# Both chunks' statistics and centring a block ahead, with three places for x, one pair of o halves and one gate

## The diff under test

- x has six places in all (three for each chunk) instead of two for each; it is loaded up to three blocks ahead. One of the places is a half of `gate_odd`, which is used as a gate only in block 1; all other blocks use `gate_even`.
- The o halves are single: both chunks use one pair (the last chunk of all uses the b halves' place).
- `norm_stats` of both chunks of block i+1 come at the beginning of block i (in blocks 1 and 2 after `split_o`), their two `norm_scale` follow each other on POOL, and one pair of transfers carries the rows of both. Both `centre` calls stand before `gate_out(i - 1, 1, 1)`; before, that of chunk 1 stood near the block's end.
- `high_b(i + 1, 1, *)` on ACT goes from the end of `attention(i, 1)` into `attention(i, 0)`; `split_b(i + 1, 1, *)` on DVE comes directly behind `split_b(i + 1, 0, 1)`, before `gate_out(i, 0, 0)`.
- On POOL `add_out(i, 0, *)` goes from the end of block i to the beginning of block i+1; `sum_v_weights` goes from the beginning of block 2 into the attention of block 1; `norm_scale` of block 2 comes ahead of `sum_weights`.

```diff
-        xt = sb("xt", [P, 2, CHUNKS, C])
+        xt = sb("xt", [P, 4, C])
-        o_hi = sb("o_hi", [P, CHUNKS, PR, T], F16)
-        o_lo = sb("o_lo", [P, CHUNKS, PR, T], F16)
+        o_hi = sb("o_hi", [P, PR, T], F16)
+        o_lo = sb("o_lo", [P, PR, T], F16)
...
+        def gate_of(i):
+            return gate_odd if i == 1 else gate_even
...
 def attention(i, c):            # DVE
-                if more and c == 0 and i > 0:
-                    norm_stats(i + 1, 1)
...
                     if more and i > 0:
                         split_b(i + 1, 0, 1)
-                        centre(i + 1, 1)
-                    gate_out(i, 0, 0)
-                    if more and i > 0:
                         split_b(i + 1, 1, 0)
                         split_b(i + 1, 1, 1)
+                    gate_out(i, 0, 0)
...
             for i in range(NB):            # DVE
+                if 2 < i < NB - 1:
+                    norm_stats(i + 1, 0)
                 if i > 1:
                     low_part(i, "a22")
                     sum_y(i, "S1")
                     sum_y(i, "S3")
+                if 2 < i < NB - 1:
+                    norm_stats(i + 1, 1)
                 if i > 0:
                     output_scale(i - 1, 1)
...
                     split_o(i - 1, 1)
+                    if i in (1, 2):
+                        norm_stats(i + 1, 0)
+                        norm_stats(i + 1, 1)
...
                     if i + 1 < NB:
-                        norm_stats(i + 1, 0)
+                        centre(i + 1, 0)
+                        centre(i + 1, 1)
                     gate_out(i - 1, 1, 1)
-                    if i + 1 < NB:
-                        centre(i + 1, 0)
...
 def attention(i, c):            # ACT
                 if i > 1 and c == 0:
                     base_z(i)
                     take_v(i, 1)
+                    if more:
+                        high_b(i + 1, 1, 0)
+                        high_b(i + 1, 1, 1)
...
-                elif more and i > 0:
-                    high_b(i + 1, 1, 0)
-                    high_b(i + 1, 1, 1)
...
 def attention(i, c):            # POOL
+                if i == 1:
+                    for name in (("T1", "T2", "T4"), ("T3",))[c]:
+                        sum_v_weights(name)
                 if c == 1:
                     sum_squares(i, 0)
                 if not is_first(g) and not is_last(g):
                     decay_state(i, c)
...
-                    if more and i > 0:
-                        norm_scale(i + 1, 1)
...
-                    add_out(i, 0, 0)
-                    add_out(i, 0, 1)
+                        add_out(i, 0, 0)
+                        add_out(i, 0, 1)
...
             for i in range(NB):            # POOL
                 if i > 0:
+                    add_out(i - 1, 0, 0)
+                    add_out(i - 1, 0, 1)
                     output_scale(i - 1, 1)
+                    if i + 1 < NB:
+                        norm_scale(i + 1, 0)
+                        norm_scale(i + 1, 1)
                     if i == 1:
                         for name in ("T1", "T2", "T4", "T3"):
                             sum_weights(name)
-                    elif i == 2:
-                        for name in ("T1", "T2", "T4", "T3"):
-                            sum_v_weights(name)
                     add_out(i - 1, 1, 0)
-                    if i + 1 < NB:
-                        norm_scale(i + 1, 0)
                     add_out(i - 1, 1, 1)
...
             for i in range(1, NB):            # SP
+                store(i - 1, 0)
+                if 2 < i < NB - 1:
+                    spread_norm(i + 1)
                 if i + 1 < NB:
                     for c in range(CHUNKS):
                         load_turned(i + 1, c)
-                for c in range(CHUNKS):
-                    store(i - 1, c)
-                    if i + 1 < NB:
-                        spread_norm(i + 1, c)
+                if i < 3:
+                    spread_norm(i + 1)
+                store(i - 1, 1)
```

More of the change, by code:

```diff
@@ L110, in program @@
         SUMS = 3 * CPH * T + 4 * CPH * BANK // 4
-        assert ARENA + SQ + C + CHUNKS * C + C + CHUNKS * 2 * T + SUMS + CHUNKS * C == RAW * C
+        x_third = sb("x_third", [P, C])
+        assert ARENA + SQ + C + C + C + C + CHUNKS * 2 * T + SUMS + CHUNKS * C == RAW * C
         gate_odd = sb("gate_odd", [P, CHUNKS, C])
-        gates = (gate_even, gate_odd)
         q_t = arena[:, Q_OFF:K_OFF].rearrange("p (r t) -> p r t", r=PR)
@@ L184, in program @@
         s_tot, s_tot_ps, s_scale = sem("w_total"), sem("w_total_ps"), sem("w_scale")
-        s_x = [[sem(f"x_loaded{k}{c}") for c in range(CHUNKS)] for k in range(2)]
-        s_out = [[sem(f"out_stored{k}{c}") for c in range(CHUNKS)] for k in range(2)]
+        s_x = [sem(f"x_loaded{k}") for k in range(6)]
+        s_out = [sem(f"out_stored{k}") for k in range(6)]
         s_stats, s_lnvar, s_rms, s_rho, s_amp, s_beta = (
@@ L205, in program @@
         s_xt = [sem(f"x_turned_loaded{c}") for c in range(CHUNKS)]
-        s_norm_out = [sem(f"norm_stored{c}") for c in range(CHUNKS)]
-        s_norm_in = [sem(f"norm_rows_loaded{c}") for c in range(CHUNKS)]
+        s_norm_out, s_norm_in = sem("norm_stored"), sem("norm_rows_loaded")
         s_centred, s_yn = sem("y_centred"), sem("y_turned_made")
@@ L216, in chunk, with x_slot, x_tile, x_turn @@
             return i * CHUNKS + c
+        def x_slot(i, c):
+            if c == 1:
+                return 2 + i % 3
+            return i % 2 if i < 4 else (5, 0, 1)[(i - 4) % 3]
+        def x_tile(i, c):
+            k = x_slot(i, c)
+            return xt[:, k, :] if k < 4 else x_third[:, :] if k == 4 else gate_odd[:, 0, :]
+        def x_turn(i, c):
+            return sum(x_slot(k, c) == x_slot(i, c) for k in range(i))
+        def gate_of(i):
+            return gate_odd if i == 1 else gate_even
+        def gate_left(i):
+            return 0 if i == 2 else i - 1
+        def o_halves(i, c):
+            return (b_hi[:, :, 0:T], b_lo[:, :, 0:T]) if (i, c) == (NB - 1, 1) else (o_hi[:, :, :], o_lo[:, :, :])
         def is_first(g):
@@ L751, in project_out @@
                         spread_gamma(i, 1)
-                    for part in (o_hi, o_lo):
-                        ins = pe.matmul(ring[:, b, :], part[:, c, cb, :], proj_q[:, cb, cs],
-                                        start=(cb == 0 and part is o_hi), stop=(cb == NCB - 1 and part is o_lo))
+                    for k, part in enumerate(o_halves(i, c)):
+                        ins = pe.matmul(ring[:, b, :], part[:, cb, :], proj_q[:, cb, cs],
+                                        start=(cb == 0 and k == 0), stop=(cb == NCB - 1 and k == 1))
                 ins.then_inc(s_pr, 1)
@@ L765, in project_out_last @@
                             pe.wait_ge(s_olo, chunk(i, c) + 2)
-                        for part in (o_hi, o_lo):
-                            ins = pe.matmul(ring[:, b, 0:cs.stop - cs.start], part[:, c, cb, :], proj_q[:, cb, cs],
-                                            start=(cb == 0 and part is o_hi), stop=(cb == NCB - 1 and part is o_lo))
+                        for k, part in enumerate(o_halves(i, c)):
+                            ins = pe.matmul(ring[:, b, 0:cs.stop - cs.start], part[:, cb, :], proj_q[:, cb, cs],
+                                            start=(cb == 0 and k == 0), stop=(cb == NCB - 1 and k == 1))
                     ins.then_inc(s_pr, 1)
@@ L957, in norm_stats @@
                 k = ln[:, (i % 2) * CHUNKS + c, :]
-                src = xt[:, i % 2, c, :]
-                dve.wait_ge(s_x[i % 2][c], DMA * (i // 2 + 1))
+                src = x_tile(i, c)
+                dve.wait_ge(s_x[x_slot(i, c)], DMA * (x_turn(i, c) + 1))
                 for half in range(HALF):
@@ L987, in centre @@
                 to = y_turned[c]
-                rows = [norm_rows[:, c, :, k].unsqueeze(1).to_broadcast([P, NCB, T]) for k in range(2)]
+                rows = [norm_rows[:, :, c, k].unsqueeze(1).to_broadcast([P, NCB, T]) for k in range(2)]
                 dve.wait_ge(s_xt[c], DMA * n)
-                dve.wait_ge(s_norm_in[c], DMA * n)
+                dve.wait_ge(s_norm_in, DMA * n)
                 dve.tensor_tensor(to, to, rows[0], ALU.subtract).then_inc(s_centred, 1)
@@ L1094, in ffn_bias @@
                 dve.scalar_tensor_tensor(
-                    out=gates[i % 2][:, c, cs], in0=bank,
+                    out=gate_of(i)[:, c, cs], in0=bank,
                     scalar=ln[:, (i % 2) * CHUNKS + c, 22:23], in1=bias[:, cs],
@@ L1101, in add_product @@
                 cs = slice(half * BANK, (half + 1) * BANK)
-                gate = gates[i % 2][:, c, cs]
+                gate = gate_of(i)[:, c, cs]
                 begins = (c, n) == (0, 0) or (c, half) == (0, 0)
@@ L1112, in begin_z12 @@
                 dve.wait_ge(s_beta, chunk(i, 0) + 1)
-                dve.wait_ge(s_add, of_half(i - 2, 0, 1))
```

(86 more changed lines are left out.)

6 lines of the change are left out of this document (3 added, 3 removed).

## What the kernel has to compute

```python
def _L0_attn_ref(x, ...):          # x (4, 1024, 1024), 16 heads of 64, chunks of 128 tokens
    h = _rmsnorm(x, qkv_norm_w, eps)
    qkv = h @ _weight_quant(qkv_w).T            # weights rounded to -1, 0, 1 times a scale
    def step(S, qkv_c):
        scores = einsum('bhtd,bhsd,hts->bhts', qi, ki, mask)
        intra = einsum('bhts,bhsd->bhtd', scores, vi)
        cross = einsum('bhtd,ht,bhde->bhte', qi, lam_t, S)
        o = scale * (intra + cross)
        kv = einsum('bhtd,ht,bhte->bhde', ki, lam_rev, vi)
        return (lam_T * S + kv, o)
    out = _rmsnorm(out, norm_w, 1e-06)
    return _rmsnorm(out, proj_norm_w, eps) @ _weight_quant(proj_w).T

xn = _layernorm(x)
s = _L0_attn_ref(xn, ...)
g = _silu(einsum('bsi,oi->bso', xn, w_ste) + bias)
return x + s * g
```

## The kernel as it stood

| | |
|---|---|
| median of 3 runs | 1431.43 us (1431.11 to 1431.52) |
| the profiled execution's own time | 1432.04 us |
| its span | 1430.8 us |
| PE busy | 1353.6 us (95%) |
| DVE busy | 938.7 us (66%) |
| ACT busy | 553.3 us (39%) |
| POOL busy | 584.3 us (41%) |
| chain that ended last | PE 74%, DVE 11%, POOL 5%, issue 4%, ACT 4%, DMA 1% |

### One profiled run, no edit

One profiled execution on the slowest core, in us unless ns is written; L12 is line 12 of the kernel. 1 busy time (PEld: TensorE's weight loads), 2 busy tenths in 40 slices (PEclk: granted clock), 3 DMA queues, 4 the chain that ended last, 5 costly groups with the idle time before them and its releaser, 6 DMA issues.

```text
span 1430.8 us, 27449 instructions
## 1 busy us (share of the span) xinstructions
PE 1353.6 (95%) x11313; PEld 936.1 (65%) x11313; DVE 938.7 (66%) x1463; ACT 553.3 (39%) x1074; POOL 584.3 (41%) x528
## 2 busy tenths in 40 slices
PE   5999987999999999999999999999999999999998
PEld 2677665676676666667666676666667676676665
DVE  7894468575756747576575756757577575756735
ACT  6892242243332524325253332524325243332511
POOL 1525636532434345243531544345333432444333
PEclk9999998999999999999999999999999999999999
DMA  9421101103011120301103020120301103021000
GB/s 365 194 89 60 34 5 60 38 2 93 5 60 37 34 60 5 93 5 60 38 1 93 5 72 26 24 70 5 93 5 60 39 1 93 5 65 33 16 16 31
DMA packets 27775, 74.70 MB, mean 52 GB/s; under 512 B 6913, under 2 KB 10753, under 8 KB 27650
## 3 DMA queue, kind: packets, MB, share of 16 engines
q1 hardware_dynamic: 27360, 72.92, 16.5%
q10 hardware_dynamic: 290, 0.02, 0.0%
HBM read 56.12 MB, written 16.81 MB: 51 GB/s over the span
## 4 chain that ended last, share of the span: by engine, by line
PE 74%; DVE 11%; POOL 5%; issue 4%; ACT 4%; DMA 1%; SPq 0%; DVEq 0%; ACTq 0%; POOLq 0%
PE ring L634 27%; PE ring L593 12%; PE ring L619 12%; PE ring L753 8%; PE att_ps L669 4%; DVE b_lo L1073 3%; ACT b_hi L1536 2%; PE att_ps L715 2%; POOL sq L1818 2%; PE att_ps L711 2%; PE ring L677 2%; DVE o_lo L1218 2%; POOL xt L1839 1%; PE ring L646 1%; DVE y_odd L993 1%
## 5 line engine op out<-in xcount | busy, mean ns | idle before, releaser
L634 PE MATMUL ring<-b_hi,qkv_q 128*128 128x256 f16 x2048 | 462.6, 277 | 33.6 <-DVE b_lo L1073 33.6
L634 PE MATMUL ring<-b_lo,qkv_q 128*128 128x256 f16 x2048 | 462.4, 277 | 0.0
L634 PEld LDWEIGHTS ring<-b_hi,qkv_q 128*128 128x128 fp8e4 x2048 | 204.5, 100 | 69.5 <-DVE b_lo L1073 40.5
L634 PEld LDWEIGHTS ring<-b_lo,qkv_q 128*128 128x128 fp8e4 x2048 | 203.3, 99 | 29.1
L753 PE MATMUL ring<-proj_q,o_hi 128*128 128x512 fp8e4 x496 | 189.4, 382 | 13.3 <-DVE o_lo L1218 13.3
L753 PE MATMUL ring<-proj_q,o_lo 128*128 128x512 fp8e4 x496 | 189.2, 381 | 0.0
L1814 POOL TENSOR_TENSOR sq<-sq,cols 128x1024 f32<-128x1024 f32 x29 | 55.0, 1896 | 216.7 <-DVE b_lo L1073 208.3
L1571 ACT ACTIVATE arena<-ring,wscale 128x512 f32<-128x512 f32 x64 | 44.0, 687 | 218.3 <-PE ring L634 218.3
L1818 POOL TENSOR_TENSOR sq<-sq 128x1024 f32<-128x1024 f32 (+1 forms) x58 | 109.7, 1892 | 4.5
L715 PE MATMUL att_ps<-arena 128*64 128x128 f32 x1024 | 94.9, 273 | 0.0
L753 PEld LDWEIGHTS ring<-proj_q,o_hi 128*128 128x128 f16 x496 | 48.9, 98 | 69.4 <-DVE o_lo L1218 14.7
(11 more groups left out here) (221 smaller groups left out, 2849.5 us busy)
## 6 DMA issues: line engine op xcount, KB each, us to landing
xt<-in_x SPq DMA_DIRECT2D x32, 512.0 KB, 3.5
out<-xt SPq DMA_DIRECT2D x31, 512.0 KB, 5.1
raw<-in_qkv_w SPq DMA_DIRECT2D x24, 512.0 KB, 15.8
y<-in_x_turned SPq DMA_DIRECT2D x14, 512.0 KB, 3.9
y_odd<-in_x_turned SPq DMA_DIRECT2D x14, 512.0 KB, 5.3
raw<-in_ffn_w SPq DMA_DIRECT2D x8, 512.0 KB, 9.7
norm_rows<-norm_out SPq DMA_DIRECT2D x28, 128.0 KB, 4.0
raw<-in_proj_w SPq DMA_DIRECT2D x6, 512.0 KB, 4.8
```

What stands on the lines that cost most here:

```text
L634: ins = pe.matmul(ring[:, b, e * BT:(e + 1) * BT], qkv_q[:, cb, o:o + P], part[:, cb, :], start=(cb == 0 and part is b_hi), stop=(cb == NC ...
```

## Expected

PE, busy 95% of the span with 74% of the chain, was the bound, so only its idle time could be won: 1431.4 - 33.6 + 3 - 10.5 + 8 = 1398.3, say 1399 us, between 1390 and 1411.

## On the chip

New time over old: 0.971, so faster.

The changed kernel takes 1390.13 us (median of 4 runs, 1388.52 to 1391.12) beside 1431.47 us before: a ratio of 0.971, 95% interval 0.9693 to 0.9727, or 41.3 us less. The forecast was 1399 us with 1390 to 1411; the gain was 9 us larger than forecast, at the very edge of the range. The profiled executions differ by 44.0 us of span (1430.8 to 1386.8); that of after was the fastest of its four, and that of before took 0.6 us more than its median.

A forecast was written before the change was run, and what follows sets the result against it.

The forecast's parts named there:

- the pause at each block's start: PE's wait in `project_qk` for chunk 1's low b half, 2.4 us in each of 14 blocks: all 33.6 us should go.
- The term for the output scale: Both chunks' statistics ahead of the output scale on DVE: PE waits 0 to 0.7 us a block, 3 us net lost.
- POOL's sum of squares: On POOL, waiting for chunk 1's low b half: claimed to start earlier with that half; no size given.
- Blocks 1 and 2: Weight sums move from block 2 into block 1: 10.5 us taken out, about 8 us lost again.
- four weight sums on POOL: Sums of 4.2 us that slowed DVE in block 2; moved into block 1, where everything on POOL is later.
- the wait for the low o half: PE's 10.5 us wait in block 2 while POOL ran the weight sums; the sum takes out all 10.5.
- The state decay: On POOL in block 1: moves from 165.35 to about 186, so PE should lose about 8 us of the 10.5.

## Looking back

### Why the time fell by more than was forecast

**The main cause is the end of the pause at each block's start.** Before, PE finished a block's last output projection and stood still until the low half of the next block's chunk 1 was made: 33.6 us in 14 waits. That was forecast to go whole, and it did. With centring and halves put back at the block's end, and the rows of means and scales in their old order, the kernel took 1431.8 us against 1430.9 us before the change (ratio 1.0008, 0.9999 to 1.0018): all the rest of the change together moves nothing by itself.

**The step that failed is the size of that term.** The forecast booked 33.6 us, the sum of the waits in the profile, and put nothing for what follows a pause. The pause was worth 49.7 us. By the matmuls' start times it was itself 36.0 us; behind it 13.8 us more were lost in the first two groups of q and k products. Of these, 11.6 us are seven stretches at half clock: in the kernel before, the granted clock over 3.4 us at a block's start was 0.57 and 0.60 in two blocks where 1.00 stands in the changed kernel, and 19 and 20 matmuls ran instead of 32 or 33. That the pause brings them, and not the place in the program, is shown by delaying only that half in the changed kernel: with pauses of 1.33 us no block start was at half clock, with 2.57 us five of 14 were (0.52 and 0.55 over 3.4 us in two of them), and the kernel took 1421.5 and 1439.6 us instead of 1390.1. The Trainium skill, "TensorE: Matmul & The Clock Gate", under "Part 1: The HAM clock gate", describes a gate that halves PE's clock when it has been idle and that activity opens. These traces agree in that half clock stood at block starts only behind pauses, and at none of the 14 block starts of the changed kernel, which had no pause; it did not follow every pause. The remaining 2.2 us are waits for the sum of squares, which POOL begins only once that same half is made.

**The term for the output scale was over-sized.** The forecast reckoned with 3 us more of waits for the output scale (`diag`, which POOL hands to PE) because both chunks' statistics stand ahead of it on DVE. PE's third q and k group lost 6.7 us instead of 5.4, so 1.3 more. Its result was there 11.4 us after the block's start (795.93 to 807.31), the late end of the forecast 9.5 to 11.4. What keeps this wait small is that POOL's sum of squares starts before the block does, which the forecast named but did not price: with the high half and the gate put back in their old order, so that the half came 0.9 us later, the wait for `diag` was 14.8 instead of 4.3 us and the kernel took 1403.1 us.

**Blocks 1 and 2 lost 4.4 us where a gain of 2.5 was forecast.** The forecast moved four weight sums on POOL from block 2 into block 1; it took 10.5 us out of block 2, the wait for the low o half beside those sums, and gave 8 back in block 1. That exchange alone came out about as forecast: with only these sums put back in block 2, block 1 took 8.8 us less and block 2 10.2 us more than in the changed kernel, and the kernel took 1390.9 us beside 1390.1, no difference that can be told. In block 1 the state decay comes behind the sums (start, us, what):

```profile
178.39 3.79 POOL v_sum L1804
182.25 3.83 POOL v_sum L1804
186.17 3.81 POOL v_sum_last L1804
189.99 0.99 POOL arena L1838
```

The state decay, at 165 before and forecast for 186, came at 190, and PE stood 3.7 us for the state that DVE adds up behind it.

What the forecast put at nothing is the early centring in these two blocks. There DVE centres both chunks, at 2 us a step or more, before it empties the bank of the output projection that a v product waits for: in block 2 it stands until 247.8 us for the rows of means and scales and empties the bank only at 255.7. PE stood 2.9 us at this place in block 1 and 3.8 us in block 2. The kernels measured here show that the early centring brings these waits: all five that have it show both, and the two that centre chunk 1 at the block's end show neither. That the path leads over this bank is read from the chain of waits. In these blocks, too, the granted clock fell to half at waits of PE, which ended at 174.7, 193.7 and 257.2 us in the changed kernel (columns: stretch and its length; busy us and instructions of PE, PEld, DVE, ACT and POOL; granted clock; DMA share, GB/s):

```profile
174.50:177.90 3.40, 3.25 (x8) 1.19 (x9) 2.49 (x5) 0.00 (x0) 3.23 (x3) 0.51 0.33 134
195.00:201.80 6.80, 6.80 (x42) 6.47 (x43) 2.85 (x6) 0.00 (x0) 6.45 (x5) 0.50 0.01 2
256.50:259.90 3.40, 2.72 (x7) 1.04 (x8) 0.00 (x0) 1.18 (x2) 3.37 (x3) 0.50 0.37 153
```

Leaving out the pause at its end, block 1 took 11.8 us more than before: 8.8 go with the sums, and the rest, about 2.9, is as long as the wait of the v product.

So the terms were -49.7 instead of -33.6, +1.3 instead of +3, and +4.4 instead of -2.5: -44.0 us in the profiled executions, where the forecast's terms add up to -33.1. Between the medians it was -41.3 us; the profiled execution of after was the fastest of its four, and that of before was slower than its median. The main term was 16.1 us too small, and the loss in blocks 1 and 2 took 6.9 us of that back: the forecast time came as near as it did partly by luck.

### What to carry to other kernels

Price a pause of the matmul engine by more than its wait row: compare how many matmuls run, and at what granted clock, in the few microseconds behind it, with a block that had no pause. Here that added 11.6 us to 36. When one wait is removed, look one step further for what waits on the same result on another engine (POOL's sum of squares here): in the kernel where that result came 0.9 us later, 12.9 us were lost. A step moved ahead for the usual block should also be followed through the first blocks, where its input may come late. And to know whether a preparing change has a cost of its own, undo only the part that uses it.

### What was not expected of the hardware

A DVE `tensor_tensor` of 128x1024 f32 with one operand broadcast from a row in SBUF took 1.22 us when that row's elements lay 8 bytes apart and 1.99 us when they lay 16 bytes apart; the order of these numbers, in SBUF and in the DRAM tensor that they come through, was the only thing changed between the two runs that show it, and the kernels' times were 1431.8 and 1455.8 us. The Trainium skill, "SBUF — State Buffer", under "Specifications (TRN2)", says that SBUF has 16-byte cachelines and wants two or more hits in a line for full bandwidth; the two durations agree with it (two elements to a line in the fast case, one in the slow). In the changed kernel itself PE waits behind the slow steps only in blocks 1 and 2, and no run here shows what the old order would bring there.

A pause of PE of a given length does not bring the clock down every time: behind pauses of 2.8 us it fell at the block start of 475.1 us and not at that of 562.0 us. What decides between them these runs do not show.
